# POOL compared with PE's progress at every indirect DMA, on a finer and tighter table

## The diff under test

The table gets more kinds of steps (transposes, squares, gate and up products, outputs), its times are others (quads from 245 us in place of 262, the shared experts from 196 in place of 215, POOL from 105 in place of 114), the slack goes from 12 us to 5 us, and POOL looks at the table after each DMA in place of every fourth.

```diff
-GROUP = 4
-assert K == 2 * GROUP and CT == GROUP
 STEP = 1.27
-SLACK = 12.0
+SLACK = 5.0
 SCATTERS = NS * CT * K
-FRONT_END = (32, 52, 74, 97, 128, 148, 169, 190)
-SHARED_AT, SHARED_STEP = 215.0, 2.8
-QUADS_AT, QUAD_STEP = 262.0, 3.05
-POOL_AT = 114.0
+EVERY = 1
+POOL_AT = 105.0
+FRONT_END = {3: 97.0, 4: 125.5, 5: 145.0, 6: 168.0, 7: 187.0}
+SHARED_AT = 196.0
+QUADS_AT = 245.0

 def progress():
     steps = []
+    def step(when, kind, count, most):
+        if count <= most:
+            steps.append((when, kind, count))
+
+    for c, end in FRONT_END.items():
+        late = 11.0 if c == EARLY + 1 else 0.0
+        step(end - 9.7, "p_gu", NM * c + 1, NM * NC)
+        step(end - 7.4, "p_x1", c, NC)
...
+        step(end, "p_gu", NM * c + 4, NM * NC)
+        step(end + 5.3 + late, "p_dn", c + 1, NC)
...
+    at = SHARED_AT
     for c in range(NC):
-        for m in range(NM):
-            steps.append((FRONT_END[c] - 2.5 * (NM - 1 - m), "front", NM * c + m + 1))
-    for n in range(SJ * NC):
-        steps.append((SHARED_AT + SHARED_STEP * n, "shared", n + 1))
+        step(at + 2.0, "p_sh", SJ * c + 1, SJ * NC)
+        step(at + 3.8, "p_sh", SJ * c + 2, SJ * NC)
+        step(at + 5.8, "p_sd", c, NC)
+        at += 5.8
     at = QUADS_AT
     for b in range(NBAT):
         at = max(at, POOL_AT + STEP * FIRST[b + 1] * CT * K + 4.0)
         for q in range(Q0[b], Q0[b + 1]):
-            at += QUAD_STEP
-            steps.append((at, "quad", q + 1))
+            step(at + 0.5, "p_tx", q + 3, NQ)
+            step(at + 1.7, "p_eg", q + 2, NQ)
+            step(at + 2.15, "p_th", q + 1, NQ)
+            step(at + 3.05, "p_eo", q, NQ)
+            at += 3.05
+    at += 4.0
     for j in range(NJ):
-        steps.append((at + 5.0 + 2.65 * j, "dense", j + 1))
-    return steps
+        step(at + 1.75, "p_dg", j + 3, NJ)
+        step(at + 2.65, "p_dd", j + 1, NJ)
+        at += 2.65
+    return [s for s in sorted(steps) if s[2] > 0]
...
-                        if k % GROUP == GROUP - 1:
+                        if (c + 1) % EVERY == 0:
                             keep_pace(c + 1)
...
-                    keep_pace(SCATTERS + c * CT * K + (k + 1) * CT)
+                        n = (c * K + k) * CT + i + 1
+                        if n % EVERY == 0:
+                            keep_pace(SCATTERS + n)
```

More of the change, by code:

```diff
@@ L84 @@
 FILL_PARTS = 4
-GROUP = 4
-assert K == 2 * GROUP and CT == GROUP
 STEP = 1.27
-SLACK = 12.0
+SLACK = 5.0
 SCATTERS = NS * CT * K
-FRONT_END = (32, 52, 74, 97, 128, 148, 169, 190)
-SHARED_AT, SHARED_STEP = 215.0, 2.8
-QUADS_AT, QUAD_STEP = 262.0, 3.05
-POOL_AT = 114.0
+EVERY = 1
[3 more added lines that the diff above has]
+QUADS_AT = 245.0
 def progress():
     steps = []
+    def step(when, kind, count, most):
[5 more added lines that the diff above has]
+        step(end - 7.4, "p_x1", c, NC)
+        step(end - 5.7, "p_gu", NM * c + 2, NM * NC)
+        step(end - 1.7, "p_gu", NM * c + 3, NM * NC)
+        step(end, "p_gu", NM * c + 4, NM * NC)
+        step(end + 5.3 + late, "p_dn", c + 1, NC)
+        step(end + 6.2 + late, "p_rs", c + 2, NC)
+        step(end + 7.4 + late, "p_yT", c + 3, NC)
+    at = SHARED_AT
     for c in range(NC):
-        for m in range(NM):
-            steps.append((FRONT_END[c] - 2.5 * (NM - 1 - m), "front", NM * c + m + 1))
-    for n in range(SJ * NC):
-        steps.append((SHARED_AT + SHARED_STEP * n, "shared", n + 1))
+        step(at + 2.0, "p_sh", SJ * c + 1, SJ * NC)
+        step(at + 3.8, "p_sh", SJ * c + 2, SJ * NC)
+        step(at + 5.8, "p_sd", c, NC)
+        at += 5.8
     at = QUADS_AT
@@ L506, in _ @@
             kept = [None]
-            signal = {"front": p_gu, "shared": p_sh, "quad": p_eo, "dense": p_dd}
+            signal = {"p_gu": p_gu, "p_x1": p_x1, "p_dn": p_dn, "p_rs": p_rs, "p_yT": p_yT, "p_sh": p_sh, "p_sd": p_sd,
+                      "p_tx": p_tx, "p_eg": p_eg, "p_th": p_th, "p_eo": p_eo, "p_dg": p_dg, "p_dd": p_dd}
             def keep_pace(n):
```

## The computation

```python
def _L0_attn_ref(x, ...):
    y = _rmsnorm(x, norm_w)
    y_conv = conv(y, conv_w) + conv_b
    y_ssm = lax.scan(lambda h, by_t: s * h + by_t, ...)      # s = tanh(a)
    x = x + y_conv + y_ssm
    z = _rmsnorm(x, mlp_norm_w)
    h = silu(z @ w_gate + b_gate) * (z @ w_up + b_up)
    return x + h @ w_down + b_down

def _L0_ffn_ref(x, ...):
    rw = _route(x, gate_w, gate_bias)       # (T, 64), 8 weights not zero in a row
    expert_out = vmap(_mlp)(Wg, Wu, Wd)     # all experts, width 88
    routed = einsum('eth,te->th', expert_out, rw)
    return routed + _mlp(x, Sg, Su, Sd)

x = _layernorm(x + _L0_attn_ref(x, ...))
x = _layernorm(x + _L0_ffn_ref(x, ...))
```

## Baseline

| | |
|---|---|
| measured, median of 3 | 706.22 us (705.26 to 707.65) |
| the profiled execution | 708.64 us, span 706.8 us |
| PE busy | 631.1 us (89%) |
| DVE busy | 484.0 us (68%) |
| ACT busy | 344.0 us (49%) |
| POOL busy | 463.9 us (66%) |
| scatters, L522, 224 | 226.7 us busy, 1012 ns each |
| gathers, L530, 224 | 222.8 us busy, 995 ns each |
| mean granted clock of PE | 0.97 |

### One profiled run, no edit

The page is one execution under the profiler, slowest core; times in us unless marked ns, Lnnn a source line. Parts: engine busy times, 40 slices in busy tenths (PEclk is TensorE's granted clock), DMA queues, the critical chain, the costliest instruction groups (busy, mean ns, idle before and its releaser), DMA issues.

```text
span 706.8 us, 13663 instructions
## 1 busy us (share of the span) xinstructions
PE 631.1 (89%) x3792; PEld 518.9 (73%) x3793; DVE 484.0 (68%) x1223; ACT 344.0 (49%) x673; POOL 463.9 (66%) x471
## 2 busy tenths in 40 slices
PE   2997877888876889999999998999999999999994
PEld 1565655666543459999999998999999986666662
DVE  5458885998743456766667777547447467878786
ACT  7498516764651125555555553455555544522432
POOL 6100007777777777777777777777777777777771
PEclk9999998999988999999999999899999999999997
DMA  8999994111111326777777787688888865321121
GB/s 259 418 424 232 357 405 179 53 46 53 53 49 52 112 77 202 224 221 222 224 225 220 221 220 210 183 234 225 228 228 227 227 193 183 96 65 52 50 82 41
DMA packets 141799, 128.49 MB, mean 182 GB/s; under 512 B 11543, under 2 KB 127087, under 8 KB 141295
## 3 DMA queue, kind: packets, MB, share of 16 engines
q1 hardware_dynamic: 127430, 98.73, 44.9%
q0 software_dynamic: 14336, 29.39, 13.4%
HBM read 56.77 MB, written 71.30 MB: 181 GB/s over the span
## 4 chain that ended last, share of the span: by engine, by line
PE 75%; DVE 16%; ACT 5%; issue 3%; DMA 0%; DVEq 0%; ACTq 0%
PE GU L815 18%; PE OT L835 13%; PE XT L804 6%; PE HT L824 6%; PE GU L872 5%; PE GU L873 5%; PE XT L881 5%; PE GU L750 2%; PE OT L622 2%; PE GU L751 2%; DVE arena L1228 2%; PE GU L605 2%; PE GU L606 2%; PE MI L766 1%; ACT arena L916 1%
## 5 line engine op out<-in xcount | busy, mean ns | idle before, releaser
L522 POOL DMA_INDIRECT xs_dram<-x1r,slots x224 | 226.7, 1012 | 153.9 <-DVE slots L1330 85.9
L530 POOL DMA_INDIRECT arena<-os_dram,slots x224 | 222.8, 995 | 68.3 <-issue 60.7
L815 PE MATMUL GU<-wgu_sb,arena 128*128 x832 | 143.5, 316 | 0.1
L815 PEld LDWEIGHTS GU<-wgu_sb,arena 128*128 128x128 f32 x832 | 125.6, 192 | 1.0 <-issue 0.5
L1457 DVE TENSOR_TENSOR mlpw_sb<-GU,mlpw_sb 128x352 f32<-128x352 f32 x104 | 54.5, 524 | 103.4 <-ACT mlpw_sb L1069 93.8
L835 PE MATMUL OT<-wd_sb,arena 88*128 x832 | 112.4, 279 | 0.9 <-ACT ol L1079 0.9
L1079 ACT ACTIVATE ol<-OT 128x512 f32<-128x512 f32 x104 | 62.1, 597 | 99.6 <-PE OT L835 99.6
L835 PEld LDWEIGHTS OT<-wd_sb,arena 88*128 88x128 f32 x832 | 102.3, 194 | 3.0 <-issue 2.5
L1069 ACT ACTIVATE mlpw_sb<-GU 128x352 f32<-128x352 f32 x104 | 48.2, 463 | 57.1 <-PE GU L815 56.1
L1466 DVE COPY arena<-HT 88x512 f32<-88x512 f32 x104 | 70.4, 677 | 0.0
L824 PE MATMUL HT<-ident,mlpw_sb 128*88 128x128 f32 x416 | 63.0, 274 | 3.0 <-DVE arena L1466 3.0
(11 more groups left out here) (182 smaller groups left out, 896.4 us busy)
## 6 DMA issues: line engine op xcount, KB each, us to landing
arena<-xs_dram SPq DMA_DIRECT2D x104, 256.0 KB
os_dram<-ol SPq DMA_DIRECT2D x104, 256.0 KB, 2.6
xs_dram<-ol SPq DMA_DIRECT2D x8, 2048.0 KB, 24.6
xs_dram<-ol SPq DMA_DIRECT2D x4, 2560.0 KB, 17.8
wgu_sb<-wgu_dram SPq DMA_DIRECT2D x1, 5632.0 KB
xs_dram<-x1r,slots POOLq DMA_INDIRECT x224, 2.2
arena<-os_dram,slots POOLq DMA_INDIRECT x224, 2.7
wd_sb<-wd_dram SPq DMA_DIRECT2D x1, 2816.0 KB
```

What stands on the lines that cost most here:

```text
L522: g.indirect_dma_start(out=xs[b], out_offset=bass.IndirectOffsetOnAxis(ap=slots[:, c:c + 1], axis=0), in_=x1r[:, t, :], in_offset=None).th ...
L530: return g.indirect_dma_start(out=gbuf[:, c % 2, i, k, :], out_offset=None, in_=os[batch_of(c)], in_offset=bass.IndirectOffsetOnAxis(ap=sl ...
L815: ins = mm(GU[:, 2 * r + i // 2, (i % 2) * 2 * I:(i % 2 + 1) * 2 * I], xg[:, r, i * P:(i + 1) * P], wgu_sb[:, bass.ds(at[i], 2 * I)], star ...
```

## A guess before measuring

PE was taken to bound the kernel through quads and dense part, with POOL close behind. A 9.8 us hold less 2.0 us of slack put 7.8 us on 706.2 us: 714.0 us, between 708.5 and 717.5.

## On the chip

Change in run time: +1.1%.

The changed kernel takes 714.34 us (median of 9 runs, 712.52 to 717.8), the kernel before 706.39 us in the same comparison (10 runs). The ratio is 1.0109 (95% interval 1.009 to 1.0128): about 8 us slower.

A forecast was written before the change was run, and what follows sets the result against it.

The forecast's parts named there:

- The place of the hold: POOL's 116th scatter waits 9.5 us for the quads' third transpose; the first hidden transpose makes it 9.8 at the 117th.
- waits on the shared experts: POOL's waits ahead of the quads: they begin the 9.8 us hold earlier and add nothing to it.
- Waits that are met are free: In POOL's DMA chain, a wait already met costs nothing beyond the 0.30 us between DMAs.
- No second hold: After the quads' hold PE stays 16 to 22 us behind the table, POOL 20 or more, within the slack of 5.
- The slack at the end: Last gather lands at 693.2 us, DVE adds it at 695.2: 2.0 us of the hold absorbed.
- two terms of the sum: POOL's hold of 9.8 us less 2.0 us of slack at the last gather: 7.8 us later.
- The way to the other side: POOL's pauses relieve DVE and PE at 192 to 260 us, quads start 10 us sooner: about 700 us; chance of faster 0.08.

The follow-up runs named there:

- the holds on the shared experts alone: The changed kernel with only the quads expected from 262 us in place of 245, shared experts still at 196: 710.64 us, ratio 1.0053.

## Afterwards

### Why the prediction was right

**The main cause.** The new table is ahead of what PE does. It expects the shared experts from 196 us and the quads (PE's work on four tiles of 128 sorted rows each) from 245 us; in the trace of the kernel before the third transpose of the quads ends at 264.9 us, where the table says 245.5. With a slack of only 5 us POOL is held between 225 and 268 us, and behind the last hold it is 10.4 us later than before (267.13 against 256.69 us at the 117th scatter). POOL's 448 indirect DMAs (224 scatters and 224 gathers in one queue) run back to back, most of them 0.95 to 1.0 us each with 0.30 us between, so most of what is lost there is still missing at the end: the last gather starts at 699.46 us in place of 690.46. DVE adds its rows at 701.98 in place of 695.19, and everything up to the end follows that add. The kernel before with one single added wait, which held POOL for 9.6 us at the 117th scatter, took 714.5 us against 714.3 us for the whole change (706.9 and 706.4 us without). With 15.8 us of lateness in place of 10.5 (the slack at 0) it took 719.0 us.

**The place of the hold was right.** The prediction read it from two rows of PE and POOL: the third transpose at 264.9 us against a scatter that would begin at 255.4 us. That scatter began at 265.50 us. It also said that waits on the shared experts only begin the hold earlier. They do: by the 114th DMA POOL was 6.1 us late, and the quads brought it to 10.0 at the 117th. The one added wait on the quads, with nothing held ahead of it, brought POOL to 9.5 us there. A step of the table holds POOL until PE has reached it, whatever has held POOL before, so holds in a row don't add: the last binding one counts.

**Waits that are met are free, as predicted.** With the table moved to where PE is (shared experts from 212, quads from 262 us) and all else of the change kept, the kernel with 357 waits took 707.6 us, ratio 0.9995 (0.996 to 1.0031).

**No second hold: right.** Behind the 117th DMA no gap of POOL is longer than the usual 0.3 us, and from the 125th to the 321st DMA the lateness stayed at 9.8 to 10.8 us.

**The slack at the end: right in kind, and two terms of the sum were off against each other.** The prediction was 9.8 us of hold less 2.0 us between the landing of the last gather and its add. In the trace the last gather moved by 9.0 us and the add by 6.8, so the slack that was used up was 2.2 us. The hold, however, was 10.4 us and not 9.8: PE's transposes came 0.33 us later in this execution, and POOL went on 0.28 us after their end, which the sum had at nothing. Behind the holds two long DMAs added 0.6 us, and then the chain of DMAs won back 2.0 us, neither of which the sum had (10.4 + 0.6 - 2.0 are the 9.0). Of the 2.0 us 1.5 came between the 353rd and the 385th DMA, where the kernel before has DMAs of 1.54, 1.35 and 1.20 us (at 579.72, 585.33 and 597.04 us) and the changed one has none above 1.07. Why these are long was not tried and stays open. Last, the end itself became longer by 0.4 us. PE stood idle for 3.91 us ahead of its last products and 3.54 us behind them (0.72 and 1.82 before), as DVE waited for gathers; in the stretch from 700 us the granted clock was 0.50, which is 1.2 GHz, the lower of its two levels, and the four transposes ahead of the last normalization took 1.13 us there. Before, they took 0.67 us at 698 us, in the stretch from 680 to 700 us with a granted clock of 0.98. So the spans differ by 9.0 - 2.2 + 0.4 = 7.2 us; the medians differ by 7.95, as the profiled execution of the kernel before was 2.2 us above its median and that of the changed one 1.5.

**Where the near hit was luck.** The slack of 2.0 us was read from an execution of 708.64 us, longer than each of the ten timed ones (705.26 to 708.28), and the sum was then added to the median, 706.2 us. Between profiled executions the slack is there: in all four kernels that were held the span grew by 1.7 to 1.9 us less than the last gather moved (7.2 against 9.0 us with the change; 5.2 against 7.1 with the single wait, 1.7 against 3.5 with the holds on the shared experts alone, 10.2 against 11.9 with the slack at 0). Between medians it doesn't show: the losses of 7.95, 7.6, 3.8 and 12.1 us are about the whole lateness of the last gather (8.5, 7.3, 3.8 and 12.0 us). An estimate fits this: in a median execution of the kernel before, 2.25 us shorter, the last add would begin near 692.9 us, just when the last gather lands (690.46 + 2.5 = 693.0), and no slack would be left. No trace of such an execution was kept, so this is not shown. If it is so, a hold that was too small, 2.0 us won back that the sum lacked and a slack that a median execution hasn't got cancelled to within 0.2 us.

**The way to the other side did not happen.** The prediction named relief for DVE and PE while POOL pauses, with quads starting 10 us sooner. They opened at 261.17 us in place of 260.84, and at 260.52 us with the slack at 0, where POOL was held longest. In all six traces they opened between 258.8 and 262.4 us. The times that the table names were not reached by holding POOL.

### What to carry to other kernels

A wait for progress costs by its lateness, not by its number: before a pacing table is set, compare each of its steps with the trace of the kernel it will run in. A hold far from the end is only harmless if the held engine has idle time behind it or slack at its last result. Here POOL had none for 430 us and at most 2 us of slack at its last result, so about three quarters of a lateness of 10.5 us stood in the end time (7.95 us). And a slack of 2 us is no firmer than the execution that it was read from: it takes more than one trace when single executions differ by as much.

### What the runs showed of the hardware that was not expected

The kernel before varies more than its first three runs told (705.26 to 707.65): in the experiments 19 runs of it gave 704.17 to 711.58 us. They fall into two groups: 13 between 704.17 and 707.76 us with a mean granted clock of 0.966 to 0.974, and six between 710.70 and 711.58 us with 0.958 to 0.963. The profiled execution of the kernel with the two start times of the table moved to 212 and 262 us, 711.31 us, shows one of the long ones. It opens the quads at the lower clock: from 262 to 266 us the granted clock was 0.50 (1.2 GHz), against 1.00 in the kernel before. Its timeline of PE:

```profile
260.02 2.58 PE L790 MATMUL MI<-sd_sb,arena 88*128 88x128 f32 x16 [1.48 <-DVE arena L1431]
262.39 1.06 PE L828 MATMUL XT<-ident,arena 128*128 128x128 f32 x4
264.31 1.09 PE L828 MATMUL XT<-ident,arena 128*128 128x128 f32 x4 [0.86 <-ACT arena L1086]
265.19 2.55 PE L839 MATMUL GU<-wgu_sb,arena 128*128 x8
267.54 0.93 PE L828 MATMUL XT<-ident,arena 128*128 128x128 f32 x4
```

The same groups in the kernel before: four transposes in 0.60 to 0.63 us and the eight products in 1.46. Its mean granted clock in 200 to 262 us was 0.86 against 0.89, and it began the quads 1.5 us later (1.1 us of it by the shared experts' outputs at 231.07 us, before at 230.01), with the third transpose ending near 268.5 us in place of 264.9. PE had stood for 1.48 us ahead of the last shared outputs in both executions, so this pause alone does not tell the two apart. Where POOL is held until the quads begin, such a run would hold it longer still; no trace here shows that together.
